# Adaptive-norm transformer block: the modulated x and the values of batches 1 to 3 are copied out of PSUM by ScalarE in place of VectorE

## The diff under test

The two functions move from VectorE's program to ScalarE's, each at the same tick as before: the modulated x of batches 1 to 3 becomes an Identity activation with the scale and shift as its per-partition scale and bias, and the values of batches 1 to 3 become a Copy activation. The waits and the semaphore that each raises stay as they were. In ScalarE's tick they stand behind the exponential of that tick and behind the small instructions of the norm, ahead of the rms, the up copy and the gate's exponential. Batch 0 stays as it was: its modulated x on VectorE, its values on ScalarE. (In the diff, the unchanged `x_modulate` of VectorE is at L1009.)

```diff
--- before.py
+++ after.py
@@ -846,6 +846,20 @@
                 act.activation(v_sb[:, 0, :, 0:D], p_bank(0, V_USE)[:, :].rearrange("p (h d) -> p h d", d=D),
                                ACT.Copy).then_inc(s_v, 1)
 
+            def x_modulate(p):
+                act.wait_ge(s_p_full, p_use(p, XT_USE) + 1)
+                act.activation(hT[:, :], ps_p[:, :], ACT.Identity, bias=shift_a[:, p:p + 1],
+                               scale=scale_a[:, p:p + 1]).then_inc(s_hT, 1)
+
+            def values(p):
+                act.wait_ge(s_p_full, p_use(p, V_USE) + 1)
+                if p >= 2:
+                    act.wait_ge(s_pv, U * (p - 1))
+                if p == 1:
+                    act.wait_ge(s_clear, 2)
+                act.activation(v_sb[:, p % 2, :, 0:D], p_bank(p, V_USE)[:, :].rearrange("p (h d) -> p h d", d=D),
+                               ACT.Copy).then_inc(s_v, 1)
+
             def rms(p, s):
                 act.wait_ge(s_p_full, p_use(p, (QSS_USE, KSS_USE)[s]) + 1)
                 act.activation(rms_inv[:, s, :], p_bank(p, (QSS_USE, KSS_USE)[s])[:, :], ACT.Ln, bias=RMS_EPS,
@@ -919,6 +933,10 @@
                     if b + 1 < B:
                         if tick == LN1_RSTD:
                             norm_rstd(0, b + 1)
+                        if tick == X_MODULATE and b >= 0:
+                            x_modulate(b + 1)
+                        if tick == values_at(b + 1)[1] and b >= 0:
+                            values(b + 1)
                         if tick == LN1_RSTD and b < 0:
                             act.wait_ge(s_w_full, 1)
                             act.activation(w_T[:, :, :].rearrange("p i c -> p (i c)"), ps_f[:, :],
@@ -1066,14 +1084,6 @@
                     for g in (2, 3):
                         dve.tensor_scalar(k_stack[:, 0, 2 * g + 1, :], pick_bank(1, g), guard_ones, None,
                                           ALU.add).then_inc(s_built_dve, 1)
-
-            def values(p):
-                dve.wait_ge(s_p_full, p_use(p, V_USE) + 1)
-                if p >= 2:
-                    dve.wait_ge(s_pv, U * (p - 1))
-                if p == 1:
-                    dve.wait_ge(s_clear, 2)
-                dve.tensor_copy(v_sb[:, p % 2, :, 0:D], p_bank(p, V_USE)[:, :].rearrange("p (h d) -> p h d", d=D)).then_inc(s_v, 1)
 
             def mod_finish():
 
@@ -1264,7 +1274,7 @@
                             ln1_apply(p)
                             if p == 0:
                                 first_modulation()
-                        if tick == X_MODULATE:
+                        if tick == X_MODULATE and p == 0:
                             x_modulate(p)
                         for s in range(2):
                             if tick == step_at(p, s, TERMS):
@@ -1276,8 +1286,6 @@
                         if p == 0 and tick == PICK[1]:
                             for e in range(2):
                                 picked_copy(e)
-                        if tick == values_at(p)[1] and p:
-                            values(p)
                     if b == 0 and tick == MOD_ROWS:
                         mod_finish()
                     if b == 0 and tick == MOD_SPREAD[-1] + 1:
```

## The program it belongs to

```python
mod = (silu(c) @ wmod).reshape(4, 6, 1, 128)
sa, ca, ga, sb, cb, gb = (mod[:, i] for i in range(6))     # ga, gb kept at least 0.25 from zero
h = layernorm(x) * (1 + ca) + sa                           # the modulated x
q, k, v = split(h @ w_qkv.T + b_qkv)                       # v: the values
q, k = rms_norm(rope(q)) * q_gamma, rms_norm(rope(k)) * k_gamma
o = softmax(q @ k.T / sqrt(8)) @ v                         # per head, 512 x 512
x = x + ga * (o @ w_out.T + b_out)
h = layernorm(x) * (1 + cb) + sb
g = silu(fp4(h) @ fp4(w_gate).T) * (fp4(h) @ fp4(w_up).T)
x = x + gb * (fp4(g) @ fp4(w_down).T)
```

## Where the time went without the edit

| what | before |
|---|---|
| median of 3 runs | 294.77 us (287.88, 294.84, 294.77) |
| the profiled execution's own time | 290.05 us |
| its span in the profile | 287.4 us |
| busy: TensorE matmul / VectorE / ScalarE / GpSimd | 223.2 / 222.3 / 191.0 / 33.4 us |
| chain that ended last: VectorE / TensorE / ScalarE / issue | 39% / 37% / 13% / 11% |
| granted TensorE clock, mean | 0.928 |
| granted clock in 40 slices of 7.2 us, in tenths | 5 in slices 5, 8, 37, 38 and 40, 7 in slices 24 and 39, else 9 |

### Its profile

One profiled execution on the slowest core, in us unless ns is written; L12 is line 12 of the kernel. 1 busy time (PEld: TensorE's weight loads), 2 busy tenths in 40 slices (PEclk: granted clock), 3 DMA queues, 4 the chain that ended last, 5 costly groups with the idle time before them and its releaser, 6 DMA issues.

```text
span 287.4 us, 5707 instructions
## 1 busy us (share of the span) xinstructions
PE 223.2 (78%) x2057; PEld 113.0 (39%) x2057; DVE 222.3 (77%) x634; ACT 191.0 (66%) x299; POOL 33.4 (12%) x39
## 2 busy tenths in 40 slices
PE   8665998798679686988698869886987988552843
PEld 6332233244334332444344234443443544331532
DVE  5697419488965898989969999698288769888882
ACT  2258687378767876986779766977897898331420
POOL 6000001442005105020001211400000000000000
PEclk9999599599999999999999979999999999995575
DMA  7910000256710003747000163490000000000000
GB/s 201 230 51 3 2 0 3 55 113 125 132 19 2 2 0 110 113 122 102 2 0 3 48 138 44 128 140 3 11 0 11 11 1 13 0 9 9 9 0 27
DMA packets 18329, 14.34 MB, mean 50 GB/s; under 512 B 2606, under 2 KB 17776, under 8 KB 18288
## 3 DMA queue, kind: packets, MB, share of 16 engines
q1 hardware_dynamic: 16924, 13.75, 22.9%
q10 hardware_dynamic: 1376, 0.20, 0.5%
HBM read 8.18 MB, written 5.77 MB: 49 GB/s over the span
## 4 chain that ended last, share of the span: by engine, by line
DVE 39%; PE 37%; ACT 13%; issue 11%; DVEq 0%; ACTq 0%
PE ps_o L677 11%; ACT probs L874 8%; PE scores L642 6%; DVE qr L1114 3%; DVE qr L1115 3%; DVE qn L1110 3%; DVE amax L1104 3%; PE scores L518 3%; PE ps_f L728 2%; DVE qm L1113 2%; DVE qm L1112 2%; DVE hid L1229 2%; PE ps_f L744 2%; DVE prod L1219 2%; PE ps_t L687 2%
## 5 line engine op out<-in xcount | busy, mean ns | idle before, releaser
L874 ACT ACTIVATE probs<-scores 128x1024 f32<-128x1024 f32 x128 | 127.0, 1027 | 30.7 <-PE scores L642 30.3
L677 PE MATMUL ps_o<-probs,v_sb 128*32 128x256 f32 x1024 | 72.1, 396 | 1.2 <-ACT oT L881 0.7
L642 PE MATMUL scores<-q_stack,k_stack 51*128 51x256 bf16 x512 | 44.1, 278 | 16.0 <-ACT probs L874 13.0
L677 PEld LDWEIGHTS ps_o<-probs,v_sb 128*32 128x32 f32 x1024 | 28.4, 111 | 35.9 <-issue 18.2
L642 PEld LDWEIGHTS scores<-q_stack,k_stack 51*128 51x128 bf16 x512 | 18.1, 95 | 45.9 <-ACT probs L874 26.4
L905 ACT ACTIVATE sig<-sig 128x352 f32<-128x352 f32 x16 | 7.9, 494 | 19.2 <-DVE sig L1223 19.2
L728 PE MATMUL ps_f<-wgu,xqT 128*128 128x352 f32 x40 | 16.5, 495 | 3.8 <-DVE x L1238 3.8
L711 PE MATMUL ps_t<-ident,n 128*128 128x128 f32 x16 | 3.8, 326 | 17.2 <-DVE o_tok L1161 9.3
L687 PE MATMUL ps_t<-ident,oT 128*128 128x128 f32 x64 | 14.2, 303 | 2.8 <-DVE x L1178 1.6
L744 PE MATMUL ps_f<-wd_gated,hqT 128*128 128x128 f32 x90 | 15.0, 310 | 1.4 <-ACT hqT L887 1.4
L1327 POOL TENSOR_TENSOR rot_sq<-rot 128x512 f32<-128x512 f32 x6 | 6.2, 1041 | 83.9 <-DVE rot L1034 83.9
(11 more groups left out here) (167 smaller groups left out, 383.0 us busy)
## 6 DMA issues: line engine op xcount, KB each, us to landing
stack_scratch<-parts SPq DMA_DIRECT2D x36, 128.0 KB, 2.4
q_stack<-stack_scratch SPq DMA_DIRECT2D x6, 384.0 KB, 6.7
k_stack<-stack_scratch SPq DMA_DIRECT2D x6, 384.0 KB, 6.2
x_sb<-in_L_attn_x SPq DMA_DIRECT2D x4, 256.0 KB, 7.0
out_dram<-x SPq DMA_DIRECT2D x16, 64.0 KB, 2.7
pick<-row_picks SPq DMA_DIRECT2D x1, 384.5 KB, 4.1
cos<-cos_rows SPq DMA_DIRECT2D x1, 256.0 KB, 4.1
sin<-sin_rows SPq DMA_DIRECT2D x1, 256.0 KB, 4.2
```

The source lines that it names most:

```text
L642: ins = pe.matmul(sc[:, j, i % 2, at:at + L // 2], head_rows(k_stack, b % 2, h, K_ROWS)[:, kt * P:(kt + 1) * P], head_rows(q_stack, b % 2, ...
L677: ins = pe.matmul(ps_o[32 * i:32 * i + 32, 0:L // 2], v_sb[:, b % 2, kt * H + 4 * g + i, :], probs[:, (2 * n + j) % 4, i % 2, at:at + L // 2],
L874: act.activation(probs[:, n % 4], sc[:, j], ACT.Exp).then_inc(s_exp, 1)
```

## A guess before measuring

The prediction took the kernel to be bound by waits passing among in-order VectorE, TensorE and ScalarE. Losses of 1.9 us less 0.9 us of relief made about 1 us slower: 295.5 us, between 288.5 and 298.0.

## Timing with the edit

Slower: a run takes 0.86% more time than it did.

| what | before | after |
|---|---|---|
| median (20 runs each) | 293.67 us | 294.10 us |
| mean (20 runs each) | 293.25 us | 294.19 us |
| lowest to highest | 287.88 to 297.14 us | 289.96 to 297.74 us |
| ratio after to before, 95% interval | | 1.0086 (1.0051 to 1.0122) |
| the profiled execution: its own time, span, mean granted clock | 290.05 us, 287.4 us, 0.928 | 294.96 us, 292.4 us, 0.902 |

The change made the kernel a little slower.

A forecast was written before the change was run, and what follows sets the result against it.

The forecast's parts named there:

- the main mechanism: Three in-order engines: work added to ScalarE between exponentials costs time only where another engine waits at that tick.
- the losses: Delays behind the operations moved to ScalarE, in the modulated x and the values, booked at 1.9 us in sum.
- the relief: VectorE sheds 4.5 us, little of it on the path; 0.9 us taken back for shorter VectorE queues elsewhere.
- 0.6 and 0.5 us for these two: Gate's exponential delayed by batch 3's modulated x (VectorE already waits 1.39 us) and values (1.91 us): 0.6 and 0.5 us lost.
- another 0.6 us for the modulated x of batch 2: During batch 1 the next scores already wait 0.76 us for exponentials, so the added ScalarE work loses 0.6 us.
- The values of batch 1: The first moved value copy falls into a 2.46 us pause of ScalarE and costs nothing.
- those of batch 2: The second moved value copy frees VectorE ahead of an operation that waited 0.36 us for TensorE anyway; no gain.
- The modulated x of batch 1: During batch 0 the copies that follow have slack; 0.2 us of loss.
- The price on ScalarE: Six added operations at 0.6 us each, from ScalarE's own copy of a bank that size; 3.6 us in all.
- The rival that the move costs time by lowering TensorE's clock: Slower case, chance 0.12: one more half-clock slice (3.6 us) plus six delayed exponentials (3.6 us), for 302 us.

## Afterwards

### Why the prediction was right, and where its terms were off

The prediction said: about 1 us slower, no real change, 295.5 us in a range of 288.5 to 298.0. The time after is 294.10 us, 0.43 us more in the median of 20 runs and 0.93 us more in the mean. The outcome and its size were right, and so was the main mechanism: a delayed exponential for which another engine already waits. That the sum came out so near was luck in part: the losses were booked 0.8 us too high and the relief 0.9 us too high, and the two made up for each other. (The net of 1.0 us on the median of three runs before, 294.77 us, makes 295.8 us and not 295.5; over 20 runs that median was 293.67 us.)

1. **The main cause.** The change is slower because ScalarE, working in order, delivers two exponentials later to a VectorE that was waiting for them. Two of the six operations cost nearly all of it: the modulated x of batch 3 and the values of batch 3. Each stands in ScalarE's list ahead of the gate's exponential, for which VectorE already waited. With the change VectorE's product waited for that exponential 2.00 us in place of 1.39 us and 2.64 us in place of 1.91 us; the waits of TensorE behind it grew by 0.59 us (1.27 to 1.86) and by 0.34 us (0.47 to 0.81), and neither was made good later. With batch 3's two operations alone on ScalarE both steps were there (0.59 and 0.33 us); with those of batches 1 and 2 alone neither was; with the three modulated x alone there was only the first, with the three value copies alone only the second. With six extra activations on ScalarE and VectorE's work left as it was, both waits were there too (1.90 and 0.83 us). The prediction had booked 0.6 and 0.5 us for these two: the first was right, the second too large by 0.2 us: the copy takes 0.60 us, but the gate's exponential behind it came only 0.3 us later than the step so far accounts for (186.60 against 181.86 us, where the exponentials ahead were 4.45 us behind). ScalarE's next instruction started 0.47 us after the copy did, before the copy's end, and the exponential behind that followed 0.26 us later where it had taken 0.44 us before, waiting for its scores.

2. **A wait that was read wrongly.** The prediction booked another 0.6 us for the modulated x of batch 2, because the next scores "already wait 0.76 us for exponentials". They did not. After the change the two exponentials ahead of it stood 0.61 and 0.33 us later, and that row still read 0.76 us, with the scores at the same place. The row belongs to the weight load; TensorE's own projection, from 94.09 us and 1.02 us long, stands in its list right ahead of it and ends at 95.11 us, as the scores begin. The exponential was only the last semaphore event that the profile had. The delay was gone at the third exponential, and the 0.6 us booked for it were not lost.

3. **VectorE's relief.** The prediction took 0.9 us back because VectorE sheds 4.5 us. It was worth next to nothing: with VectorE's two operations cut to a sliver (3.2 us less work) and ScalarE left alone, the exponentials of batches 2 and 3 gained 0.05 us, and the time, compared at the same mean granted clock, was 0.2 us less, with an interval of 0.6 us either way. Ahead of the modulated x VectorE waits for TensorE, behind it for TensorE or ScalarE, so less work there only lengthens the next wait. After the change the wait ahead of the copy of the turned channels rose from 4.7 to 8.7 us, while the 3.0 us ahead of the modulated x were gone. The Trainium skill, in "Perfetto Trace Analysis", section "Optimizing Scalar/DVE Operations", says that moving some work to ScalarE may make sense if VectorE is saturated. VectorE's 77% against ScalarE's 66% here was no saturation at the places of the six operations.

4. **The small terms.** The values of batch 1 were to cost nothing, and those of batch 2 to gain nothing: the trace shows 0 and 0.08 us of loss. The modulated x of batch 1 was booked at 0.2 us and cost 0.08 us. The lasting steps in the starts of the exponentials sum to about 1.1 us (0.59, 0.33, 0.08, 0.08), against 1.9 us booked as loss and 1.0 us after the 0.9 us taken back.

5. **The price on ScalarE.** It was put at 0.6 us each, 3.6 us in all. The value copies took 0.61 us; the modulated x, which reads scale and bias by partition, took 0.78 us; together 4.2 us. The delay that the modulated x of batch 3 caused was still 0.6 us: with its wait for the turned x it set ScalarE's next instruction back by 1.00 us, and 0.39 us of that fell into a pause ahead of the next exponential, which had waited for its scores before.

The rival that the move costs time by lowering TensorE's clock has nothing for it in the averages: the mean granted clock was 0.9130 over 20 runs with the change and 0.9131 over 58 runs without. The scatter leaves 0.006 either way, which at 1.5 us for each 0.01 is 0.9 us. Between the two profiled executions it did make most of the 5.0 us between their spans. What stays open: the ratio of 1.0086 stands for 2.5 us (1.5 to 3.6), and the steps account for about 1.1 us of it; the comparison at the same mean clock gives 0.8 us (0.3 to 1.3). Each kernel has one trace; each of the two steps stands in all four traces in which its operation is on ScalarE, and in none of the other three. And all seven kernels lie within 1 us of the kernel before at equal clock; with the operations of batches 1 and 2 alone, where no step was found, the time still came out 0.9 us longer (0.3 to 1.5), and with those of batch 3 alone only 0.2 us longer (-0.4 to 0.8). The times can't confirm the cause; the traces do.

### What to carry to other kernels

Before work is moved from the busier engine to the less busy one, read what each waits for at that tick: VectorE was the busier one here, but at the places of the moved work a wait for another engine took up the freed time (3.2 us less work brought 0.05 us), and the receiving engine stood on the way of the next result. Before a wait is booked as a price, look whether the engine that waits has an instruction of its own still running; the releaser in the row can be a semaphore event that was not the last to matter. And where runs scatter by more than the effect, compare the starts of one repeated instruction through both traces: lasting steps of 0.3 us were plain there, while 12 runs gave an interval of 0.6 us either way. The clock and a late transfer make such jumps too, so a step counts when it comes again in every kernel that has the operation and in none that lacks it.

### What the runs showed of the hardware

An activation of 128x512 from PSUM took 777 ns with scale and bias each read by partition, and 605 ns (median of three) as a plain copy, 172 ns more. Reading a table in SBUF, the same pair took 814 and 641 ns, 173 ns apart. The Trainium skill, in "ScalarE: Activation LUTs", section "What ACT_TABLE_LOAD costs", states about 93 ns for each such operand; an estimate from it is 186 ns for two. The runs come near that.

More of the time went with the granted clock than with the change. Over 58 runs of the kernel before, the times lay between 289.43 and 297.53 us and the mean granted clocks between 0.893 and 0.946; the fitted line is 1.5 us less for each 0.01 more. One place shows it. After the same pause of TensorE (1.90 us in both traces, waiting for VectorE), the next 3.5 us ran at the half level, 1.2 GHz, with the change and at full level, 2.4 GHz, before (window, busy time and count of PE, PEld, DVE, ACT and POOL, granted clock, DMA share, GB/s); after, then before:

```profile
139.70:143.20 3.50, 3.43 (x25) 1.80 (x27) 2.81 (x13) 1.48 (x3) 0.00 (x0) 0.51 0.02 5
```

```profile
137.40:140.90 3.50, 2.56 (x33) 1.37 (x33) 3.02 (x14) 2.74 (x5) 0.00 (x0) 1.00 0.02 5
```

The 16 matmuls with the values that follow took 1.94 us in place of 1.07 us, and the exponentials from there on stood 1.55 us further behind. Why the clock fell in one execution and not in the other, the runs do not show.
